# Softplus series in another block, three Newton steps, and a projection in three runs

**Profile.** One profiled execution on the slowest core, in us unless ns is written; L12 is line 12 of the kernel. 1 busy time (PEld: TensorE's weight loads), 2 busy tenths in 40 slices (PEclk: granted clock), 3 DMA queues, 4 the chain that ended last, 5 costly groups with the idle time before them and its releaser, 6 DMA issues. The chain is left out here.

```text
span 1234.4 us, 20695 instructions
## 1 busy us (share of the span) xinstructions
PE 1010.8 (82%) x5784; PEld 799.4 (65%) x5784; DVE 912.8 (74%) x1786; ACT 735.1 (60%) x1318; POOL 758.6 (61%) x656
## 2 busy tenths in 40 slices
PE   0789978999735699998999999987568996999971
PEld 0578868999624555555565565643257886999961
DVE  5557865786592499999998989899855786666565
ACT  1345534655642787787877878778234553555562
POOL 4346513554662598887979797988335651555575
PEclk9889979999977999999999999999878997999996
DMA  5612254443450000000000000000062224444266
GB/s 172 248 65 91 71 168 157 139 139 112 148 168 3 3 2 4 2 5 2 4 2 4 2 4 2 2 2 2 1 239 74 95 72 115 146 143 137 98 204 230
DMA packets 80890, 101.09 MB, mean 82 GB/s; under 512 B 17680, under 2 KB 69136, under 8 KB 80656
## 3 DMA queue, kind: packets, MB, share of 16 engines
q1 hardware_dynamic: 66880, 63.94, 17.0%
q0 software_dynamic: 13056, 35.80, 8.0%
q10 hardware_dynamic: 848, 0.04, 0.0%
HBM read 54.30 MB, written 44.45 MB: 80 GB/s over the span
## 5 line engine op out<-in xcount | busy, mean ns | idle before, releaser
L1802 POOL TENSOR_TENSOR at_feat<-at_feat,at_p 128x1024 f32<-128x1024 f32 x132 | 251.0, 1906 | 55.6 <-DVE at_p L1745 34.2
L1398 PE MATMUL at_psS<-at_feat,at_tri 128*128 128x512 f32 x528 | 248.1, 596 | 10.3 <-DVE at_prod L1664 9.4
L1664 DVE TENSOR_TENSOR at_prod<-at_psS,at_qs 128x1024 f32<-128x1024 f32 x132 | 160.3, 1214 | 26.7 <-PE at_psS L1398 26.6
L1680 DVE TENSOR_REDUCE at_y<-at_prod 128x64 f32<-128x1024 f32 x132 | 159.7, 1209 | 0.2
L1398 PEld LDWEIGHTS at_psS<-at_feat,at_tri 128*128 128x128 f32 x528 | 94.2, 189 | 89.7 <-issue 86.9
L1812 POOL TENSOR_TENSOR at_turns<-at_kvs,theta_turns 128x1024 f32<-128x1024 f32 x66 | 130.4, 1977 | 9.0 <-ACT at_kvs L1551 9.0
L1186 POOL DMA_INDIRECT slots_y<-f1wide,f1index x72 | 69.2, 961 | 96.9 <-DVE f1index L973 47.4
L1186 POOL DMA_INDIRECT slots_y<-f2wide,f2index x72 | 69.9, 971 | 90.4 <-ACT f2wide L769 51.0
L1420 PE MATMUL at_psW<-wchi,at_xh 128*128 128x288 f32 x264 | 87.7, 332 | 40.0 <-ACT at_qs L1513 37.3
L1520 ACT ACTIVATE at_psA<-at_turns 128x512 f32<-128x512 f32 x132 | 78.9, 598 | 55.0 <-DVE at_turns L1672 54.9
L1178 POOL DMA_INDIRECT slots_x<-f1wide,f1slot x64 | 65.1, 1018 | 59.8 <-DVE f1slot L914 25.7
(11 more groups left out here) (414 smaller groups left out, 2954.4 us busy)
## 6 DMA issues: line engine op xcount, KB each, us to landing
f1wide<-slots_x SPq DMA_DIRECT2D x72, 129.0 KB
f2wide<-slots_x SPq DMA_DIRECT2D x72, 129.0 KB
x_all<-in_x SPq DMA_DIRECT2D x8, 512.0 KB, 9.1
expert_raw<-in_w1t SPq DMA_DIRECT2D x8, 512.0 KB, 7.4
expert_raw<-in_w2t SPq DMA_DIRECT2D x8, 512.0 KB, 10.2
f1y_low<-slots_y SPq DMA_DIRECT2D x16, 256.0 KB, 3.2
f1wide<-slots_y SPq DMA_DIRECT2D x16, 256.0 KB, 3.5
f2y_low<-slots_y SPq DMA_DIRECT2D x16, 256.0 KB, 4.1
```

Source lines behind the costliest of these rows:

```text
L1398: ins = pe.matmul(psS[j % 2][:, i * GN:(i + 1) * GN], tri1[:, :], feat[n % 2][:, j * PCOLS + i * GN:j * PCOLS + (i + 1) * GN], start=True, ...
L1664: v.tensor_tensor(shape(prod[j][:, :]), shape(psS[j % 2][:, :]), q.unsqueeze(2).to_broadcast([P, 2, REP, HM]), ALU.mult).then_inc(prod_don ...
L1680: v.tensor_reduce(y[n % 2][:, j * HM:(j + 1) * HM], prod[j][:, :].rearrange("p (c g m) -> p g c m", c=2, m=M), AX.XY, ALU.add).then_inc(su ...
L1802: g.tensor_tensor(f, f, w, ALU.mult).then_inc(v_ready, 1)
```

**Starting point.**

- median of three runs: 1236.55 us
- profiled execution, its span: 1236.17 us, 1234.4 us
- setup: last GpSimd operation ends: 30.77 us
- setup: softplus series on GpSimd: 17.13 to 26.05 us
- attention: busy in 20 us from 700 us: PE 19.09, DVE 19.28, ACT 17.28, POOL 17.75 us
- memory projection: start to start of two matmuls: 0.13 us (657.17, 657.30)
- first tile's normalisation in the second layer begins: 898.08 us

**Computes.**

```python
x = x + 0.5 * ffn(layernorm(x), ...)     # shared expert + top 2 of 8 experts, relu squared
x = x + attention(layernorm(x), ...)
x = x + 0.5 * ffn(layernorm(x), ...)

# attention, 4096 tokens, D = 256, K = 32 heads of H = 8, M = 8 angles
z = x @ W_in
z_mem = causal_conv(z[..., :288], conv_k)            # 4 taps
k_val, s_raw, q = z_mem[..., :256], z_mem[..., 256:], z[..., 288:]
p_w = exp(clip(score_scale * s_raw, -20, 20) - softplus(slopes) * distance)
phi = k_val[..., None] * theta
den, num_re, num_im = cumsum(p_w), cumsum(p_w * cos(phi)), cumsum(p_w * sin(phi))
out = sums over M of (num_re, num_im) / max(den, 1e-4) with q
y = silu(out_re * norm * diag(W_re) + out_im * norm * diag(W_im))
return y @ W_out
```

**Patch.** The softplus series leaves setup's GpSimd block: setup keeps only the sum e + 2 and the reciprocal, in a tile that lives on, and the first feed-forward layer's GpSimd block computes the series after its iotas and before its first scatter. The inverse root takes three Newton steps, not four, in setup, at the end of the first layer and at the end of attention. The 24 matmuls of a tile's memory projection, before in two runs of 12 (after the first and the second sums), go in runs of 9, 9 and 6, the third after the third sums.

```diff
-    for _ in range(4):
+    for _ in range(3):
         ch.link(v.tensor_tensor(t, y, y, ALU.mult))
         ch.link(v.tensor_tensor(t, t, var, ALU.mult))
         ch.link(v.tensor_scalar(t, t, -0.5, 1.5, ALU.mult, ALU.add))
         ch.link(v.tensor_tensor(y, y, t, ALU.mult))
...
-                g.tensor_scalar(z2, e_, 2.0, None, ALU.add).then_inc(sp_sum, 1)
-                g.wait_ge(sp_part, 1)
-                ch.link(g.tensor_tensor(z, e_, r, ALU.mult))
-                ch.link(g.tensor_tensor(z2, z, z, ALU.mult))
-                ch.link(g.memset(q, 1.0 / 19.0))
-                for n in range(17, 0, -2):
-                    ch.link(g.tensor_tensor(q, q, z2, ALU.mult))
-                    ch.link(g.tensor_scalar(q, q, 1.0 / n, None, ALU.add))
...
-                ch.link(g.tensor_scalar(k["slope"][:, :], q, -1.0, None, ALU.mult))
+                g.tensor_scalar(k["soft"][:, K:2 * K], k["soft"][:, 0:K], 2.0, None, ALU.add).then_inc(sp_sum, 1)
                 g.wait_ge(w1_high, 1)
                 g.tensor_tensor(shared1("lo"), by_block(w1raw[:, :]), shared1("hi").bitcast(F32), ALU.subtract)
...
                 g.iota(dumpi[:, :], pattern=[[P, UNITS_E]], base=TOP * TOKENS, channel_multiplier=1).then_inc(iota_ready, 1)
+                if first:
+
+                    e_, z2, r, above, q = (k["soft"][:, i * K:(i + 1) * K] for i in range(5))
+                    sp = Chain(g, softplus)
+                    sp.link(g.tensor_tensor(r, e_, r, ALU.mult))
+                    sp.link(g.tensor_tensor(z2, r, r, ALU.mult))
+                    sp.link(g.memset(q, 1.0 / 19.0))
+                    for n in range(17, 0, -2):
+                        sp.link(g.tensor_tensor(q, q, z2, ALU.mult))
+                        sp.link(g.tensor_scalar(q, q, 1.0 / n, None, ALU.add))
...
+                    g.tensor_scalar(k["slope"][:, :], q, -1.0, None, ALU.mult)
...
-                    cb, total = half, CB * TAPS * 3
-                    i = half * (total // 2)
-                    for j in range(TAPS):
+                    total = CB * TAPS * 3
+                    i = third * 9
+                    for b in (range(0, 3), range(3, 6), range(6, 8))[third]:
+                        cb, j = divmod(b, TAPS)
                         at = cb * XW + column(m, j)
...
-                    if half == 1:
+                    if third == 2:
                         ins.then_inc(mem_ready, 1)
...
                     project_memory(n + 6, 1)
                     sums(n, 2)
+                    project_memory(n + 6, 2)
                     transposes(n)
```

More of the change, by code:

```diff
@@ L120, in build @@
         k["qscale"] = sb(top, "q_scale", [P, 2 * H])
+        k["soft"] = sb(top, "softplus", [P, 5 * K])
         k["ident"] = sb(top, "ident", [P, P])
@@ L206, in setup @@
         wr = sb(c, "raw_wr", [P, CB * E])
-        small = sb(c, "small", [P, 4 * H + 8 * K])
+        small = sb(c, "small", [P, 4 * H + K])
         ipos = sb(c, "ipos", [P, NT], I32)
@@ L213, in setup @@
         w1_high, w2_high, wr_high = sem("w1_high"), sem("w2_high"), sem("wr_high")
-        sp_in, sp_exp, sp_sum, sp_part, consts = sem("softplus_in"), sem("softplus_exp"), sem("softplus_sum"), sem("softplus_part"), sem("consts")
+        sp_in, sp_exp, sp_sum, consts = sem("softplus_in"), sem("softplus_exp"), sem("softplus_sum"), sem("consts")
         g_chain, v_chain = sem("setup_pool_chain"), sem("setup_dve_chain")
@@ L239, in _ @@
                 act.wait_ge(small_in, 16 * 4)
-                slopes, less, above = (small[:, 4 * H + i * K:4 * H + (i + 1) * K] for i in (0, 1, 6))
+                slopes, less, above = small[:, 4 * H:4 * H + K], k["soft"][:, 0:K], k["soft"][:, 3 * K:4 * K]
                 act.activation(less, slopes, ACT.Abs).then_inc(sp_in, 1)
@@ L265, in _ @@
                 g.tensor_tensor(k["qscale"][:, H:2 * H], small[:, H:2 * H], small[:, 3 * H:4 * H], ALU.mult)
-                o = 4 * H
-                e_, z, z2, q, r, above = (small[:, o + i * K:o + (i + 1) * K] for i in range(1, 7))
                 g.wait_ge(wr_in, 16)
@@ L275, in _ @@
                 g.wait_ge(sp_exp, 1)
-                g.tensor_scalar(z2, e_, 2.0, None, ALU.add).then_inc(sp_sum, 1)
-                g.wait_ge(sp_part, 1)
-                ch.link(g.tensor_tensor(z, e_, r, ALU.mult))
-                ch.link(g.tensor_tensor(z2, z, z, ALU.mult))
-                ch.link(g.memset(q, 1.0 / 19.0))
-                for n in range(17, 0, -2):
-                    ch.link(g.tensor_tensor(q, q, z2, ALU.mult))
-                    ch.link(g.tensor_scalar(q, q, 1.0 / n, None, ALU.add))
-                ch.link(g.tensor_tensor(q, q, z, ALU.mult))
-                ch.link(g.tensor_scalar(q, q, 2.0, None, ALU.mult))
-                ch.link(g.tensor_tensor(q, q, above, ALU.add))
-                ch.link(g.tensor_scalar(k["slope"][:, :], q, -1.0, None, ALU.mult))
+                g.tensor_scalar(k["soft"][:, K:2 * K], k["soft"][:, 0:K], 2.0, None, ALU.add).then_inc(sp_sum, 1)
                 g.wait_ge(w1_high, 1)
@@ L310, in _ @@
                         v.wait_ge(sp_sum, 1)
-                        v.reciprocal(small[:, 4 * H + 5 * K:4 * H + 6 * K], small[:, 4 * H + 3 * K:4 * H + 4 * K]).then_inc(sp_part, 1)
+                        v.reciprocal(k["soft"][:, 2 * K:3 * K], k["soft"][:, K:2 * K])
                 ch.link(ins)
@@ L391, in ffn @@
         fold_done, fold_hi, q_folded, q_hi = s("fold_done"), s("fold_hi"), s("q_folded"), s("q_hi")
+        softplus = s("softplus_chain")
         c_scaled, c_mixed, c_added, stored = s("c_scaled"), s("c_mixed"), s("c_added"), s("stored")
@@ L1167, in _ @@
                 g.iota(dumpi[:, :], pattern=[[P, UNITS_E]], base=TOP * TOKENS, channel_multiplier=1).then_inc(iota_ready, 1)
+                if first:
[7 more added lines that the diff above has]
+                        sp.link(g.tensor_scalar(q, q, 1.0 / n, None, ALU.add))
+                    sp.link(g.tensor_tensor(q, q, r, ALU.mult))
+                    sp.link(g.tensor_scalar(q, q, 2.0, None, ALU.mult))
+                    sp.link(g.tensor_tensor(q, q, above, ALU.add))
+                    g.tensor_scalar(k["slope"][:, :], q, -1.0, None, ALU.mult)
                 for n in range(GROUPS):
@@ L1400, in sums, with project_memory @@
                     ins.then_inc(sums_ready, 1)
-                def project_memory(m, half):
+                def project_memory(m, third):
                     if not tile(m):
@@ L1405, in project_memory @@
                     g = group_of(m)
-                    if half == 0:
+                    if third == 0:
                         pe.wait_ge(xh_ready, CB * (g + 1))
```

**After the run.** Change in run time: -0.67%.

| | before | after |
|---|---|---|
| median, seven runs each | 1239.52 us | 1230.74 us |
| lowest to highest | 1234.94 to 1244.65 us | 1229.29 to 1231.74 us |
| ratio, 95% interval | | 0.9933 (0.9912 to 0.9955) |
| span of the profiled execution | 1234.4 us | 1229.2 us |

The ratio is 8.3 us of 1239.5, with an interval of 5.6 to 10.9 us. The two profiled executions differ by 5.2 us. Where they differ is read from the start times (us) of the same instruction in both traces; the lead is before minus after.

The account below looks back on a forecast made before the run. The prediction took setup to be bound by GpSimd at its end and attention by VectorE; 5.3 (setup) + 1.8 (Newton steps) + 6 (attention) = 13 us saved, so 1223.5 us, range 1214 to 1232 us.

Parts of the forecast that it names:

- The likelier case: Whole kernel: over 1% faster, chance 0.52, against 0.45 for within 1% and 0.03 for slower.
- Attention, forecast 6 us: Attention: running sums reach VectorE earlier, saving 0.8 us in four tiles, over 33 tiles about 6 us.
- Setup, forecast 5.3 us: End of setup: without the softplus series GpSimd's two subtractions end at 25.45 us instead of 30.77, 5.3 us saved.
- The Newton step, forecast 1.8 us at two ends and nothing in setup: Ends of first layer and attention: VectorE runs the 0.90 us step alone, 1.8 us saved; in setup hidden beside GpSimd.
- The series in the first layer, forecast free: First layer: the moved softplus series costs nothing, as GpSimd idles 16.42 us before its first scatter.
- The feared loss: Attention: ScalarE stands still at its projection copy, slipping 0.6 us in 33 tiles, 20 us, for 1249 us; slower: chance 0.03.

**Why the prediction was right about attention and wrong about setup.**

The kernel was forecast 13 us faster, at 1223.5 us; it became 8.3 us faster, at 1230.74, near the slow end of the range of 1214 to 1232 us. The likelier case, over 1% faster at a chance of 0.52, did not come. The forecast's three terms, 5.3 + 1.8 + 6 us, measured 1.66 + 0.9 + 4.84 = 7.4 us in the traces, inside the interval of the whole gain (5.6 to 10.9 us).

The main cause that the traces show is the memory projection in three runs: VectorE gets attention's running sums earlier, and attention's products took 4.84 us less. With that part alone the kernel before went from 1237.78 to 1234.25 us (4.2 us, interval 2.1 to 6.4). With the projection put back into two runs VectorE's wait for the sums rose from 11.9 to 22.3 us again, and the products took 454.77 us, as long as before (453.88). The times alone do not rank the parts: without the projection's change the kernel was still 5.2 us faster (1.6 to 8.8).

- **Attention, forecast 6 us: right in mechanism, slightly smaller.** The sums were to come earlier by six matmuls at most, which was to save 0.1 us in each of the two steps of four that transpose, 0.4 and 0.2 in the others. Averaged over tiles 4 to 29 of the two traces the four kinds of step save 0.08, 0.14, 0.43 and 0.07 us, 0.72 in four steps (the twelve steps that really transpose, up to tile 21, only 0.04 each), and the first to last product took 4.84 us less. The forecast counted 33 tiles at the full sum. That the transposing steps would gain so little was forecast from the high half of the transposed block, which comes no earlier than before; this cap is there as a new wait of VectorE, 5.7 us in nine waits from 500 to 860 us. With the third run moved behind the transposes this wait disappeared, attention's products took another 9.2 us less, and the kernel 1217.6 us.
- **Setup, forecast 5.3 us: the step that failed.** That GpSimd's two subtractions can end at 25.45 us without the series held (25.53), but the conclusion that the block ends there did not. The subtractions now fall on VectorE's chain for the inverse roots, which had run beside the short operations of the series and ended at 26.12 us. Two of its 0.2 us operations took 2.30 and 2.23 us, the chain ended at 28.90, and 1.66 us was saved at the first load. With the subtractions cut into sixteen pieces sixteen of the chain's operations were through by the time GpSimd ended, and the load came at 28.30 us, 1.1 sooner still. So here GpSimd's long instruction holds VectorE's operation. The Trainium skill says so in SBUF — State Buffer, section "Who interferes with whom": "A DVE instruction with two SBUF inputs contends with a GpSimd instruction that reads SBUF"; the trace agrees, for a tensor_tensor of two SBUF inputs at 2.30 us. By the same section a tensor_scalar contends only in a mode with two ports; the one here took 2.23 us, and no run shows its mode.
- **The Newton step, forecast 1.8 us at two ends and nothing in setup: half of it, and the third place counts.** At the end of attention the second layer starts 0.9 us earlier relative to the last product (15.17 us behind it before, 14.26 after). At the end of the first layer VectorE was not alone on the path: GpSimd's drain, the instruction that closes its queue, takes 8.58 us after its last addition there and ended 1.3 us after VectorE. With the fourth step put back there, attention still began 8.43 us after GpSimd. In setup the step was to hide beside GpSimd, but there VectorE now ends the block: a fourth step of 0.90 us would have ended it at 29.8 us and not 28.90, so about 0.9 of the 1.66 us saved there is the step's. This is an estimate from these times; it was not run.
- **The series in the first layer, forecast free: right.** GpSimd still waits 9.06 us for the slots of the first scatter behind it.
- **The feared loss, attention slower because ScalarE waits for the later projection: the wait came, the loss did not.** ScalarE waits 6.3 us in seven waits at its copy of the projection, from 500 to 860 us; of 32 steps compared one late one grew clearly, tile 27's from 13.50 to 14.24 us; why is not shown.

What stays open is a difference of 2.6 us, which the noise could hold. Setup and the end of attention give 2.6 us in the traces, but the kernel with both and without the projection's change measured 5.2 us (1.6 to 8.8). The feed-forward layers from first scatter of tokens to first scatter of results took 129.9 to 135.9 us in seven traces, the second layer's with the same code in all of them, so single traces cannot settle such a remainder. The first layer may hold it: its first scatter of results began at 181.52 and 182.93 us in the two traces with the old setup, at 177.68 to 181.51 in the five with the new one. No run shows that the change is the cause.

**What to carry to other kernels.**

When work is taken off an engine's end, list what else still has to finish before that barrier and what the remaining work will now run beside: here two long GpSimd instructions slid onto VectorE's short chain and stretched it, and cutting them into pieces gave 1.1 us of it back. Moving matmuls behind a result that another engine awaits helps only up to the next result that the same queue owes; look for that one, and put the movable work behind it too. A block's end is the last of all engines' exits, the drains of their queues among them.

**What the runs showed of the hardware.**

- GpSimd's exit from a feed-forward block, whose GpSimd issues indirect DMAs, takes a drain of 8.57 to 8.58 us in all seven traces, and the kernel's own end has it too (from 1219.5 us in the changed kernel). At attention's end, without such DMAs, it is 0.73 us (the kernel before). That the DMAs are the cause was not tried.
- A VectorE operation of 0.2 us took 2.30 us beside one GpSimd subtraction of 2.35 us, and 0.35 to 0.40 us beside pieces of it; the eight pieces together took 3.33 us.
- In the second layer's first 50 us TensorE's granted clock differed between the two traces, though the layer's code is the same: in the 10 us from about 20 us after the layer's start it was 0.83 in the kernel before and 0.67 in the changed one, in the 10 us after the next 10 it was 1.00 and 0.87. Full rate is the upper level, 2.4 GHz, half of it 1.2; a value between is a mean over both. TensorE was busy for 8.34 and 8.12 us of the first of these stretches. The changed kernel lost 2.79 us in that layer before its first scatter of results. In the first layer it was the other way round: from 60 to 70 and 70 to 80 us the clock was 0.67 and 0.78 in the kernel before (TensorE busy for 6.90 and 10.00 us), 0.74 and 1.00 in the changed one (7.11 and 9.78 us), and the changed kernel gained 4.35 us there. That the clock is the cause of either was not tried.

The stretches of the second layer, two of the kernel before and three of the changed one (us, then busy us of PE, PEld, DVE, ACT, POOL, granted clock, DMA share, GB/s):

```profile
917.97:927.97 10.00, 8.34 (x40) 6.95 (x38) 6.36 (x22) 2.94 (x5) 7.81 (x8) 0.83 0.30 107
...
937.97:947.97 10.00, 9.75 (x60) 8.05 (x59) 4.90 (x17) 2.37 (x5) 5.41 (x6) 1.00 0.24 86
...
909.60:919.60 10.00, 8.12 (x33) 6.96 (x32) 5.30 (x19) 2.34 (x4) 7.41 (x8) 0.67 0.31 106
919.60:929.60 10.00, 6.90 (x32) 6.13 (x31) 4.97 (x14) 5.60 (x11) 7.56 (x9) 0.67 0.26 93
929.60:939.60 10.00, 10.00 (x64) 9.03 (x63) 3.13 (x14) 0.73 (x2) 5.64 (x6) 0.87 0.26 93
```
